# Thirteen tables kept whole in a recommendation kernel, with gathers, padding and the fill order rearranged

### Which function is being tuned?

```python
e = jnp.stack([tbl_f[ids[:, f]] for f in range(26)], axis=1)      # 7 tables of 1,000 rows, 10 of 1,250
combined = jnp.concatenate([e, r_dense_x[:, None, :]], axis=1)    # 27 rows of 128 for each sample
z = jnp.einsum('bfd,bgd->bfg', combined, combined)[:, TRIU_I, TRIU_J]
h = jnp.maximum(jnp.concatenate([z, r_dense_x], 1) @ W_top1 + b_top1, 0.0)   # 479 to 512
h = jnp.maximum(h @ W_top2 + b_top2, 0.0)                                    # 512 to 256
y = h @ W_top3
```

### What does the change do?

The number of whole tables goes from 12 to 13, all of them are split, and each is loaded by a DMA of its own. There are 26 gathers. The padding of `embT` is cleared by two memsets ahead of the gathers, and the eight pieces that copy the dense row stand behind every third gather. VectorE limits the ids of the whole tables ahead of those of the gathers. ScalarE makes two high parts between the copies of the spread ids. The low part of tables 0, 1 and 12 is made in two halves, that of the others in one instruction. Three groups of tile 1 are filled late: two after the first half of tile 0's interaction, one after the second. VectorE empties the last two of them.

```diff
@@ -23,7 +23,7 @@
-NHOT = 12
+NHOT = 13
 HOT = sorted(range(NF), key=lambda f: (ROWS[f], f))[:NHOT]
 COLD = [f for f in range(NF) if f not in HOT]
 NCOLD = len(COLD)
@@ -36,7 +36,7 @@
 NCH = [-(-ROWS[f] // P) for f in HOT]
-LOADS = [[0], [1], [2, 3, 4], [5, 6, 7], [8, 9], [10, 11]]
+LOADS = [[t] for t in range(NHOT)]
 LOAD_OF = {t: n for n, ts in enumerate(LOADS) for t in ts}
 CH0 = [sum(NCH[:t]) for t in range(NHOT)]
 NCHUNK = sum(NCH)
@@ -44,16 +44,15 @@
 PAIR = 2
-NPAIR_HOT = NHOT // PAIR
-assert NHOT % PAIR == 0
+NPAIR_HOT = -(-NHOT // PAIR)
 NPLACE = 2
-NATIVE = [0, 1, 2]
-SPLIT = [3, 4, 5, 6, 7, 8, 9, 10, 11]
-assert sorted(NATIVE + SPLIT) == list(range(NHOT))
+SPLIT = list(range(NHOT))
+
+FIRST_READ = [0, 1, 2]
 NHIGH, NLOW = 5, 4
-AHEAD = 4
+AHEAD = 6
 SPLIT_CH = max(NCH[t] for t in SPLIT)
@@ -88,22 +87,20 @@
-
-PAD_SIZE, DENSE_SIZE = 16, 32
-PIECES = ([("pad", 0, b) for b in range(0, P, PAD_SIZE)] + [("dense", 0, b) for b in range(0, P, DENSE_SIZE)]
-          + [("pad", 1, b) for b in range(0, P, PAD_SIZE)] + [("dense", 1, b) for b in range(0, P, DENSE_SIZE)])
-FIRST_PIECE = 2
-
-
-def pieces_until(kind, s):
-    return sum(1 for k, tile, _ in PIECES if k == kind and tile <= s)
-
-
-
-EARLY = [("O", 0), ("O", 1), ("T", 0, 0), ("O", 2), ("O", 3), ("T", 0, 1), ("O", 4), ("O", 5), ("T", 0, 2),
-         ("O", 6), ("T", 0, 3), ("O", 7), ("O", 8), ("T", 1, 0), ("O", 9), ("T", 1, 1), ("O", 10), ("O", 11)]
-
-LATE = [("T", 1, 2), ("T", 1, 3)]
+DENSE_SIZE = 32
+PIECES = [(s, b) for s in range(NTILE) for b in range(0, P, DENSE_SIZE)]
+FIRST_PIECE, EVERY = 3, 3
+
+
+def pieces_until(s):
+    return sum(1 for tile, _ in PIECES if tile <= s)
+
+
+
+EARLY = [("O", 0), ("O", 1), ("O", 2), ("T", 0, 0), ("O", 3), ("O", 4), ("T", 0, 1), ("O", 5), ("O", 6), ("O", 7),
+         ("T", 0, 2), ("O", 8), ("O", 9), ("T", 0, 3), ("O", 10), ("T", 1, 0), ("O", 11), ("O", 12)]
+
+LATE = [("T", 1, 1), ("T", 1, 2), ("T", 1, 3)]
 FILLS = EARLY + LATE
 NEARLY = len(EARLY)
 FILL_OF = [FILLS.index(("O", t)) for t in range(NHOT)]
@@ -118,7 +115,7 @@
 def pair_tables(j):
-    return range(PAIR * j, PAIR * (j + 1))
+    return range(PAIR * j, min(PAIR * (j + 1), NHOT))
 def hot_runs(j):
@@ -191,9 +188,9 @@
         early_sb = sb("early_sb", [P, EARLY_WIDTH])
         ident_sb, dense_t = (early_sb[:, EARLY_PARTS[name]] for name in ("ident", "dense_t"))
-        spare = raw[:, 0:CH0[len(NATIVE)], :].rearrange("p c e -> p (c e)")
+        spare = raw[:, 0:CH0[len(FIRST_READ)], :].rearrange("p c e -> p (c e)")
         SPARE_PARTS, spare_width = laid_out(h1=NH1 * BLK, z=DENSE * BLK, h2=NH2 * BLK)
-        assert spare_width <= CH0[len(NATIVE)] * P and NATIVE == LAID[0:len(NATIVE)]
+        assert spare_width <= CH0[len(FIRST_READ)] * P and FIRST_READ == LAID[0:len(FIRST_READ)]
         h1, z, h2 = (spare[:, SPARE_PARTS[name]].rearrange("p (k b) -> p k b", b=BLK) for name in ("h1", "z", "h2"))
         weights_sb = sb("weights_sb", [P, WEIGHT_WIDTH])
         w2_sb, w3_sb, b1_sb, b2_sb = (weights_sb[:, WEIGHT_PARTS[name]] for name in ("w2", "w3", "b1", "b2"))
@@ -208,7 +205,7 @@
         bank_of = [[dots[s][:, PER_ZBANK * k:PER_ZBANK * (k + 1), :].rearrange("p i g -> p (i g)")
                     for k in range(NZBANK)] for s in range(NTILE)]
-        spread_bank = bank_of[0] + [bank_of[1][3], bank_of[1][2]]
+        spread_bank = bank_of[0] + [bank_of[1][3], bank_of[1][2], bank_of[1][1]]
         assert NPAIR_HOT <= len(spread_bank)
         def fill_bank(n):
@@ -278,6 +275,14 @@
         def low_of(t):
             return tab_lo[SPLIT.index(t) % NLOW]
+        def low_parts(t):
+
+            half = NCH[t] // 2
+            return [(0, half), (half, NCH[t])] if t in (0, 1, NHOT - 1) else [(0, NCH[t])]
+
+        def lows_until(t):
+            return sum(len(low_parts(u)) for u in SPLIT if u <= t)
+
         def wait_buffer(engine, t, buffers):
             if SPLIT.index(t) >= buffers:
@@ -306,7 +311,7 @@
                 load_tables(n)
             sp.dma_start(weights_sb[:], d["weights"]).then_inc(weights_in, 16)
-            sp.wait_ge(table_lo, 2 * (SPLIT.index(W1_TABLES[-1]) + 1))
+            sp.wait_ge(table_lo, lows_until(W1_TABLES[-1]))
             sp.dma_start(w1_sb, d["w1"].rearrange("p (k h) -> p k h", h=H1)).then_inc(w1_in, 16)
             for s in range(NTILE):
@@ -324,25 +329,22 @@
         @block.gpsimd
         def _(pool):
             def behind_gather(i):
-                if not 0 <= i - FIRST_PIECE < len(PIECES):
+                n, others = divmod(i - FIRST_PIECE, EVERY)
+                if others or not 0 <= n < len(PIECES):
                     return
-                kind, s, b = PIECES[i - FIRST_PIECE]
-                done = sum(1 for k, _, _ in PIECES[:i - FIRST_PIECE + 1] if k == kind)
-                if kind == "pad":
-                    samples = slice(P * s + b, P * s + b + PAD_SIZE)
-                    nc.gpsimd.memset(embT[:, samples, NF + 1:PITCH], 0.0).then_inc(pad_zero, 1)
-                    pool.wait_ge(pad_zero, done)
-                else:
-                    if done == 1:
-                        pool.wait_ge(early_in, 16)
-
-                    half, part, i0 = b // (P // 2), b // PART // 2 % NPART, b // 2 % PART
-                    source = dense_t[:, part_cols(s, part)].rearrange("d (h e i) -> d h e i", h=2, e=2)
-                    samples = slice(P * s + b, P * s + b + DENSE_SIZE)
-                    nc.gpsimd.tensor_copy(embT[:, samples, 0].rearrange("d (i e) -> d e i", e=2),
-                                          source[:, half, :, i0:i0 + DENSE_SIZE // 2]).then_inc(dense_put, 1)
-                    pool.wait_ge(dense_put, done)
-
+                s, b = PIECES[n]
+                if i == FIRST_PIECE:
+                    pool.wait_ge(early_in, 16)
+
+                half, part, i0 = b // (P // 2), b // PART // 2 % NPART, b // 2 % PART
+                source = dense_t[:, part_cols(s, part)].rearrange("d (h e i) -> d h e i", h=2, e=2)
+                samples = slice(P * s + b, P * s + b + DENSE_SIZE)
+                nc.gpsimd.tensor_copy(embT[:, samples, 0].rearrange("d (i e) -> d e i", e=2),
+                                      source[:, half, :, i0:i0 + DENSE_SIZE // 2]).then_inc(dense_put, 1)
+                pool.wait_ge(dense_put, n + 1)
+
+            for s in range(NTILE):
+                nc.gpsimd.memset(embT[:, cols(s), NF + 1:PITCH], 0.0).then_inc(pad_zero, 1)
             pool.wait_ge(clamped, 3)
             for s in range(NTILE):
                 for n in range(NCOLD):
@@ -379,8 +381,10 @@
             def keep_behind(j):
                 act.wait_ge(ids_spread, j + 1)
-                nc.scalar.copy(behind[:, PAIR * j:PAIR * (j + 1), :],
-                               spread_bank[j][:].rearrange("p (t b) -> p t b", b=BLK)).then_inc(behind_ready, 1)
+                ts = pair_tables(j)
+                nc.scalar.copy(behind[:, ts[0]:ts[-1] + 1, :],
+                               spread_bank[j][:, 0:BLK * len(ts)].rearrange("p (t b) -> p t b", b=BLK)
+                               ).then_inc(behind_ready, 1)
             def make_high(t):
                 act.wait_ge(tables_in[LOAD_OF[t]], 16)
@@ -409,11 +413,15 @@
                 nc.scalar.activation(h2[:, 0, cols(s)], second_bank(s, 0), ACT.Relu, bias=b2_sb[:, 0:1]
                                      ).then_inc(h2_by_scalar[s], 1)
+
+            rounded = 0
             for j in range(NPAIR_HOT):
                 keep_behind(j)
-
-
-            rounded = 0
+                if j > 0 and rounded < PAIR:
+                    make_high(rounded)
+                    rounded += 1
+
+
             for n in range(NEARLY):
                 while rounded < len(SPLIT) and FILL_OF[SPLIT[rounded]] - AHEAD <= n:
                     make_high(SPLIT[rounded])
@@ -436,6 +444,12 @@
         def _(dve):
             nc.vector.memset(hot_ids[:], 1.0).then_inc(hot_cleared, 1)
+            dve.wait_ge(hot_in, 16)
+            dve.wait_ge(hot_cleared, 1)
+            hot_raw, hot_least, hot_top = hot_lim[:, 0:BLK], hot_lim[:, BLK:BLK + 1], hot_lim[:, BLK + 1:BLK + 2]
+            nc.vector.tensor_scalar(hot_ids[0:NHOT, :], hot_raw, hot_least, hot_top, ALU.max, ALU.min)
+            nc.vector.tensor_scalar(hot_ids[SIGN_ROW:SPREAD_ROWS, :], hot_raw, 0, None, ALU.is_lt
+                                    ).then_inc(hot_clamped, 1)
             dve.wait_ge(ids_in, 16)
             ids_raw = ids_lim[:, 0:NTILE, :]
             rows, top = (ids_lim[:, NTILE + k:NTILE + k + 1, :].broadcast_to([P, NTILE, NCOLD]) for k in range(2))
@@ -446,17 +460,11 @@
             dve.wait_ge(clamped, 2)
             nc.vector.scalar_tensor_tensor(out=ids_ok[:], in0=ids_neg[:], scalar=0, in1=top,
                                            op0=ALU.max, op1=ALU.min).then_inc(clamped, 1)
-            dve.wait_ge(hot_in, 16)
-            dve.wait_ge(hot_cleared, 1)
```

(55 more changed lines are left out.)

### What did one profiled run look like?

One profiled execution on the slowest core, in us unless ns is written; L12 is line 12 of the kernel. 1 busy time (PEld: TensorE's weight loads), 2 busy tenths in 40 slices (PEclk: granted clock), 3 DMA queues, 4 the chain that ended last, 5 costly groups with the idle time before them and its releaser, 6 DMA issues.

```text
span 77.1 us, 1651 instructions; the slowest of 8 cores (75.2 to 77.1 us)
## 1 busy us (share of the span) xinstructions
PE 64.2 (83%) x644; PEld 58.4 (76%) x644; DVE 45.4 (59%) x126; ACT 38.6 (50%) x82; POOL 38.2 (50%) x56
## 2 busy tenths in 40 slices
PE   0019299999999999778998998859699999999990
PEld 0006077888889999677997897849499999999960
DVE  1064995060699799999999930009799971011130
ACT  3307700530693698993579631107999981110211
POOL 1037888877888887888888887720000000000000
PEclk9999999999999999999999999999999999999999
DMA  1799989999999999995111111210001000000000
GB/s 24 223 285 312 288 298 322 306 287 331 336 332 319 328 325 297 396 342 204 47 34 34 43 34 34 55 47 13 0 13 22 13 13 0 0 9 0 0 0 1
DMA packets 2840, 11.49 MB, mean 149 GB/s; under 512 B 1188, under 2 KB 1317, under 8 KB 2193
## 3 DMA queue, kind: packets, MB, share of 16 engines
q1 hardware_dynamic: 1882, 9.38, 37.9%
q0 software_dynamic: 896, 1.84, 8.6%
q10 hardware_dynamic: 55, 0.18, 1.0%
HBM read 11.29 MB, written 0.00 MB: 146 GB/s over the span
## 4 chain that ended last, share of the span: by engine, by line
PE 77%; issue 7%; DVE 5%; DMA 4%; ACT 3%
PE dots L533 18%; PE dots L539 12%; PE dots L541 11%; PE dots L552 11%; PE dots L563 9%; PE dots L545 5%; PE dots L571 5%; DMA ids_lim<-ids_cold 4%; DVE hot L461 4%; PE dots L561 3%; PE dots L566 2%; ACT embT L393 2%; PE dots L577 1%; PE dots L511 1%; ACT behind L382 1%
## 5 line engine op out<-in xcount | busy, mean ns | idle before, releaser
L349 POOL DMA_INDIRECT emb<-tbl,ids_ok x28 | 30.2, 1080 | 11.9 <-DVE ids_ok L447 4.6
L461 DVE TENSOR_SCALAR hot<-behind 128x512 fp32r<-128x512 f16 (+1 forms) x54 | 19.5, 433 | 5.0 <-PE dots L533 3.2
L539 PE MATMUL dots<-hot,tab_hi 128*128 128x256 f32 x82 | 20.6, 291 | 0.5 <-issue 0.5
L541 PE MATMUL dots<-hot,tab_lo 128*128 128x256 f32 x82 | 19.9, 282 | 0.0
L539 PEld LDWEIGHTS dots<-hot,tab_hi 128*128 128x128 f32 x82 | 15.6, 191 | 0.9 <-issue 0.9
L541 PEld LDWEIGHTS dots<-hot,tab_lo 128*128 128x128 f32 x82 | 15.7, 191 | 0.0
L533 PE MATMUL dots<-hot,raw 128*128 128x256 f32 x48 | 13.7, 452 | 1.5 <-DVE hot L461 1.5
L471 DVE TENSOR_TENSOR tab_lo<-raw,tab_hi 128x640 fp32r<-128x640 f32 (+1 forms) x18 | 12.6, 758 | 2.8 <-ACT tab_hi L388 2.8
L533 PEld LDWEIGHTS dots<-hot,raw 128*128 128x128 f32 x48 | 10.9, 232 | 4.0 <-DVE hot L461 2.0
L393 ACT COPY embT<-dots 128x256 f32<-128x256 f32 x12 | 7.6, 633 | 11.9 <-PE dots L541 5.5
L388 ACT CAST tab_hi<-raw 128x1280 fp32r<-128x1280 f32 (+1 forms) x9 | 10.8, 1200 | 5.2 <-DMA raw<-hot_tables 5.2
(11 more groups left out here) (31 smaller groups left out, 45.1 us busy)
## 6 DMA issues: line engine op xcount, KB each, us to landing
raw<-hot_tables SPq DMA_DIRECT2D x2, 1280.0 KB
raw<-hot_tables SPq DMA_DIRECT2D x1, 1664.0 KB
raw<-hot_tables SPq DMA_DIRECT2D x1, 1536.0 KB, 11.7
raw<-w SPq DMA_DIRECT2D x1, 1536.0 KB
raw<-hot_tables SPq DMA_DIRECT2D x2, 512.0 KB, 4.1
weights_sb<-weights SPq DMA_DIRECT2D x1, 516.0 KB
emb<-tbl,ids_ok POOLq DMA_INDIRECT x28
early_sb<-early SPq DMA_DIRECT2D x1, 192.0 KB
```

The lines of the kernel that those rows point to most:

```text
L349: nc.gpsimd.indirect_dma_start(emb[s][:, n, :], None, cold_tables[n], bass.IndirectOffsetOnAxis(ids_ok[:, s, n:n + 1], 0),).then_inc(gathe ...
L461: last = nc.vector.tensor_scalar(hot[j % NPLACE][:, BLK * at:BLK * (at + len(ts))].rearrange("p (t b) -> p t b", b=BLK), behind[:, ts[0]:t ...
L539: nc.tensor.matmul(bank[:, 0:BLK], high_of(t)[:, c, :], hot_chunk(t, c), start=(c == 0), stop=False)
L541: last = nc.tensor.matmul(bank[:, 0:BLK], low_of(t)[:, c, :], hot_chunk(t, c), start=False, stop=(c == NCH[t] - 1))
```

### What were the times without the change?

| what | value |
|---|---|
| measured time, median of 3 (range) | 79.14 us (78.96 to 79.29) |
| the profiled execution: its own time, its span on the slowest core | 79.27 us, 77.1 us |
| spans of the 8 cores | 75.2 to 77.1 us |
| busy, share of the span: PE, PEld, VectorE (DVE), ScalarE (ACT), GpSimd (POOL) | 83%, 76%, 59%, 50%, 50% |
| DMA busy in tenths, 40 slices | 1799989999999999995111111210001000000000 |
| VectorE busy in tenths, 40 slices | 1064995060699799999999930009799971011130 |
| TensorE: 164 matmuls of split tables, starts apart in the chain of waits | 0.12 us |
| TensorE: one group of four transpositions in the chain of waits | 0.44 us |

### What was expected?

Up to the interaction VectorE and TensorE were taken to share the limit, and within it VectorE now works in the path. A gain of 0.5 us and a loss of 1.4 made it 0.9 us slower: 80.0 us, range 79.0 to 81.0.

### Faster or slower?

New time over old: 1.0196, so slower.

| kernel | time, median (range) | ratio to the kernel before, 95% interval |
|---|---|---|
| before | 79.22 us (78.96 to 79.30) | |
| with the change | 81.01 us (80.39 to 81.06) | 1.0196 (1.0112 to 1.028) |
| with the change, a second chip | 80.64 us (79.46 to 81.12), before there 79.26 us | 1.0069 (1.0013 to 1.0125) |

The kernel became slower.

The account below looks back on a forecast made before the run.

Parts of the forecast that it names:

- the front: Ahead of the interaction: VectorE's shorter chain lets the interaction start near 48.0 instead of 48.5 us, 0.5 gained.
- VectorE in the path of the interaction: Before tile 1's half: transpositions, emptying 512 columns, dots and last gather take 4.9 instead of 3.55 us, 1.4 lost.
- the first slow products: At the start of VectorE's chain in the front: it may wait 0.4 us for them.
- the forecast's own 1.9 us: End of the front: after the last low part, five chunks take 1.2 us and the copy 0.7.
- Behind it nothing changes: After VectorE's work within the interaction: no change in time was expected.
- The strongest way to the other side: Front much shorter, late groups hidden behind the interaction's own stalls: 78.6 us; faster by over 0.5% had chance 0.18.

Follow-up runs that it names:

- the old late part: Changed kernel with tile 1's second group of transpositions put back ahead of the interaction, leaving two late groups: 77.82 us, ratio 0.9841.
- the late part alone: Kernel before, with tile 1's second group of transpositions moved between the halves of tile 0's interaction and VectorE emptying the last two groups: 80.98 us, ratio 1.0199.

### Why was the prediction right in its direction, and what it missed?

It was forecast that the kernel becomes about 0.9 us slower, 80.0 us: the front (all that comes ahead of the interaction) gains 0.5 us, VectorE's new order within the interaction, the late part, loses 1.4 us, and nothing else changes. Measured were 81.01 us against 79.22, a ratio of 1.0196 (1.0112 to 1.028), at the upper edge of the range that was given, 79.0 to 81.0; on a second chip it was 80.64 against 79.26 us, 1.0069 (1.0013 to 1.0125). The direction was right. Of the three steps one was right, one was mis-sized, and the third was wrong. The two errors went opposite ways, so it is partly luck that the sum came as near as it did.

**VectorE in the path of the interaction: right.** The forecast was that VectorE, which now empties 512 columns before it places tile 0's dots and the last group after them, holds up tile 1's half by 1.4 us. On a core that nothing disturbed, the time from the start of the interaction to tile 1's half grew from 5.76 to 7.09 us, by 1.33, and TensorE's wait there from 0.72 to 1.72 us. VectorE's rows give the pieces: 1.12 for the 512 columns, about 2.5 for the dots, 0.37 for the last group, forecast as 1.1, 2.5 and 0.3. With this part alone put into the old kernel it took 80.98 us, a ratio of 1.0199 (1.0128 to 1.027).

**The front: a term too small, and a path that had changed.** A gain of 0.5 us was forecast, from a VectorE chain of 39.3 us that ends at 46.1 us and sets the start of the interaction 1.9 us later, at 48.0. On that core the chain took 37.8 us and ended at 44.07 us. Each pair of tables was a little shorter than counted, and no 0.4 us was lost waiting for the first slow products. Part of the first is the low part made in one instruction: for a pair of 8-chunk tables it took 2.34 us instead of 2.50, and a pair with its one-hot matrices took 5.14 us (16.70 to 21.84) where 5.38 was counted. But VectorE's end no longer set the start. By the forecast's own 1.9 us the interaction would have begun at 46.0 us; it began at 47.59 us, because TensorE, whose last wait for a low part had ended at 39.07 us, was still multiplying. That is 1.27 us earlier than before on that core, and 1.0 in the median of the eight cores (47.5 instead of 48.5).

That a second instruction costs something of its own is also what the Trainium skill says, in "Perfetto Trace Analysis", DVE / Act Engine Instruction: a fixed cost for each instruction, since the next may not start to read before the one ahead has finished executing. The rows agree in direction, with 0.16 us for the two instructions saved.

With the new front and the old late part the kernel took 77.82 us, ratio 0.9841 (0.9786 to 0.9897): 1.3 us faster than before, of which about 0.3 come from a last late group of one transposition instead of two (5.44 us from the start of the interaction to tile 1's half instead of 5.76). The thirteenth table was not the loss. How the front's gain divides between TensorE's fewer plain chunks, the earlier ids and the padding was not tried.

**"Behind it nothing changes": wrong, and this is the main cause of the measured loss on the first chip.** With the front and the late part as measured, the two cancel on the undisturbed core (span 76.1 us against 76.0) and nearly do so elsewhere: on the second chip the cores whose clock stayed at 1.00 have a median span of 75.9 against 75.6 us on the die with cores 4 to 7, and of 77.3 against 76.6 us on the die with cores 0 to 3. What made the slowest core slower is TensorE's clock. Behind the longer wait the granted clock fell from 1.00 to 0.50 on some cores, and the 128 matmuls of tile 1's interaction took 5.49 us there instead of 3.94, 1.55 more. In all four executions on the first chip the slowest core had a mean clock below 1.0 and a span of 78.6 to 79.2 us, where no core at 1.00 was above 77.8. In the two profiled executions with the change the clock fell behind that wait on 3 and on 2 of 8 cores, in that of the kernel before on none. The slowest of them had also fallen once in the front, at 26 to 29.5 us, where TensorE had waited 1.05 us for a gather and 0.84 us for VectorE's one-hot matrix; its interaction began 1.5 us later than on the undisturbed core, and its span was 79.2 us. Such falls in the front are not new: one core of the kernel before had one.

The evidence that the wait brings on the fall is of two kinds. In six profiles, a wait of 1.71 to 1.81 us with nothing in it was followed by a fall on 7 of 24 cores (the change on two chips, and the late part alone), a wait of 0.51 or 0.72 us on none of 16, and the long wait filled with 14 idle matmuls on none of 8. And in this last kernel, which does more work and whose tile 1's half starts no earlier, 8 of 10 executions lay from 79.44 to 79.80 us, where the change without them had 5 of 11 below 80 us on the same chip; its median was 79.52 us, ratio 1.0021 (0.9983 to 1.0059). By the means over all executions there, 79.40 before, 79.73 with the wait filled and 80.28 with the change, about 0.55 us of the 0.9 are the clock and 0.3 are what front and late part leave; with so few executions this split is rough. Counted over all executions and cores, the mean granted clock was below 0.99 on 26 of 88 with the change (and 10 of 32 on the first chip), 14 of 32 with the late part alone, 6 of 80 with the wait filled, 1 of 32 with the old late part, and 13 of 152 in the kernel before. These counts take in the falls in the front; where in an execution they fell is seen in the profiled ones alone. Why one core falls behind the wait and its neighbour does not stays open.

The forecast counted the longer wait as time only and did not speak of the clock. A wait of 1.7 us where there had been 0.7 was on each core also a chance, of about 3 in 10, of losing 1.55 us more. Whether the kernel pays for it depends on which core falls: on the second chip 10 of 11 executions had a fallen core, but only the six that had one on the slower die, cores 0 to 3, took 80.64 us or more.

The two levels are those of the Trainium skill, "TensorE: Matmul & The Clock Gate", What's actually happening: the clock gate lets the array run at 2.4 GHz once it has been busy and at 1.2 GHz, the default, otherwise. The trace agrees: whole stretches stand at 1.00 or 0.50, and only those in which the level changes lie between.

**The strongest way to the other side** was a front so much shorter that the kernel becomes faster, 78.6 us, with the late groups hidden behind stalls. Its first half came true, and with the old late part the kernel took 77.82 us. The second half did not: the late groups lengthened the path by 1.33 us.

### What carries over to other kernels?

An engine's wait ahead of a run of matmuls costs its own length and, where it grows as here from 0.7 to 1.7 us, can bring the chance that the clock falls behind it. With eight cores of which the slowest counts, read the granted clock by core before blaming work. When a gain in one part and a loss in another are about equal, try each part alone: here the new front, which looked expensive with its thirteenth table and 7 us more work for VectorE, was worth 1.3 us together with the shorter last group, and moving one group of transpositions and one copy lost more than that. If a wait cannot be avoided, matmuls that nobody reads can keep the clock up: with 14 of them the mean fell from 80.28 to 79.73 us.

### What did the runs show of the hardware?

Not every slow stretch of TensorE stands in the recorded clock. At the start of the changed kernel the split matmuls of 256 columns began 0.21 us apart until 15.6 us on core 0, then 0.12 us apart, while the granted clock of the page reads 1.00 throughout:

```profile
15.43 0.41 PE L543 MATMUL dots<-hot,tab_lo 128*128 128x256 f32 x1
15.64 0.36 PE L541 MATMUL dots<-hot,tab_hi 128*128 128x256 f32 x1
15.84 0.28 PE L543 MATMUL dots<-hot,tab_lo 128*128 128x256 f32 x1
15.96 0.28 PE L541 MATMUL dots<-hot,tab_hi 128*128 128x256 f32 x1
```

The Trainium skill, "TensorE: Matmul & The Clock Gate", Wait — 56ns, not 53.3ns?, says that matmuls issued back to back start apart by their columns divided by the clock while it is at 1.2 GHz; for 256 columns that is an estimate of 0.213 us, and the 0.21 us of the trace agree. In the fall on core 5, where the record does read 0.50, the same matmuls began 0.21 us apart too (from 26.4 to 29.2 us). So we read the distances between starts as showing the lower level where the record does not. On core 5 the change came at 12.35 us, so cores of one execution differ by 3 us in it.

The stall in the first half of the interaction (64 matmuls over 2.9 to 3.7 us instead of 2.1, so 0.8 to 1.6 us) met several cores of one die at a time, in all of the kernels: cores 1, 2 and 3 of the kernel before, cores 4, 6 and 7 of the first execution with the change, cores 0 to 3 in all four kernels of the second chip. Its cause was not looked for and stays open. Where it stands on one die, a fall of the clock on the other die costs the kernel less than its 1.55 us.
